# A cross attention and six attention and feed-forward layers on one core: last rotary product ahead of the inverse norms, bias products and first projections in the mixing stage, output units in the draining steps

## The chip, the core and the metric

One core of a Trainium2 chip (trn2) runs the whole program. The metric is the device time of one execution, in microseconds (us). All tensors are float32; matrix products of weights are split in a high and a low part of a shorter float type, which are multiplied separately and summed.

## The reference, cut to what matters

64 sequences of 64 tokens, 128 channels: 4096 tokens, 32 rows of tiles of 128.

```python
x = x + xattn(layernorm(x), ctx, ctx, gates, outnorm)      # 4 heads, gated, scan over the sequence
y = layernorm(x)
for i in range(6):                                         # 16 heads of 64, windows of 32
    q, k, v = split(shift(y) @ Wqkv[i])
    q, k = l2norm(q) * qs[i], l2norm(k) * ks[i]
    q, k = q*cos*scale + rotate_half(q)*sin*scale, k*cos/scale + rotate_half(k)*sin/scale
    y = softmax(8 * q @ k.T + band) @ v @ Wo[i] + y
    a, gate = split(layernorm(shift(y), g[i], b[i]) @ W1[i] + b1[i])
    y = a * gelu(gate) @ W2[i] + b2[i] + y
x = x + y
```

The l2 norm needs one inverse square root per head and token. The layernorm's shift `b[i]` passes through `W1[i]` as a constant, the bias products: `W1[i].T @ b[i]`, added to `b1[i]` once for all layers.

## The kernel before

Each engine has its own program, and semaphores order them. There are four parts.

**Gates and scan.** Loads of x and the context by SyncE (L306 to L327), their layernorm, transposes and gate products, then a scan over the sequence of the gates: TensorE transposes its inputs (L670, L671) and waits for VectorE's scan, with `warm(4)` (four products without use, L533) in each of two waits.

**Mixing, in 8 units of 512 tokens** (loop `i` from -2 to 9 on ACT and DVE). TensorE forms `weight_rows`, `mixing_scores`, `mixed_values` (L634) and transposes the normalised result to `xT` (`x1_transposes`, L646; ScalarE copies it out, L1023). `x1_mean` and the rate of unit u come from VectorE and ScalarE (L1404, L999, L1014); GpSimd scales and centres (L380 to L403). Between the transposes of units 6 and 7 stand 12 warm-up products. On VectorE the band and the rotary tables `tabs` (L1423, L1424) are made at `i == UNITS`, the last but one turn.

**Six layers of 16 pairs.** One step takes 256 tokens (4 sequences), two tiles `a` (0, 1) of 128: `project` (six outputs u, L706 to L708: high by high, high by low, low by high), `sum_squares` (ScalarE squares L1055, VectorE reduces L1435), `rotary` (L1445 cosine, L1448 sine, from PSUM), `newton_ops` (L1450 to L1475: nine dependent operations that turn the sums of squares into `rinv`), `rotary_sum` (L434, GpSimd), `scale_qk` (L443, GpSimd), `transposes` (L718), `scores` (L735), softmax, `prob_transposes` (L748), `values` (L766), `out_product` (L779) and the feed-forward (`ffn_up` L808, `ffn_hidden` L1543, `ffn_down` L821, `ffn_residual` L1552). They are pipelined over up to five pairs by hand: step k works on the projections of pair k and on the scores of pair k-1, the feed-forward of k-3 and k-4. All steps have one fixed order, as written in each engine's `step(k, q, L)`; unrolled for the first steps of a layer, then a loop, and an outer loop over layers 1 to 5. The norm chain, for instance, is one dependent row on VectorE, near the end of `step`:

```python
                rotary(k, 1, 2)
                sum_squares(k, 1, 3)
                newton_ops(k)
                rotary(k, 1, 3)
                ffn_hidden(k - 3, 0)
```

`bias_products_at` (72 matmul instructions of one column each, L577) stands in step 1 of layer 0 ahead of the transposes of pair 0; VectorE adds them (L1295 to L1308) and TensorE waits for that (`vec_ready`).

**The end.** Four draining steps (q from 16 to 19) finish the last pairs; then TensorE transposes eight units of xT back (L873 to L879), VectorE adds them to `xtok` (L1626), and SyncE stores each unit (L346).

Of the kernel before, what the change touches and what calls it, by code (L numbers as in the profile page):

```python
# [68 lines left out]
def transformer_program(nc, x, ctx_in, wgate, bgate, outnorm, wqkv, qscale, kscale, wo, w1, w2, vec,  # L69
                        rot_c, band_c, causal_c, out):  # L70
    with ExitStack() as stack:
# [19 lines left out]
        WOB, CEB, DNB = O1, T0, P[2]  # L91

# [78 lines left out]
        cT = [early_c[u // 4][:, (u % 4) * 512:(u % 4) * 512 + 512] for u in range(UNITS)]  # L171
        xlT = [xT[:, u * 512:(u + 1) * 512] for u in range(UNITS)]
# [99 lines left out]

        def since(eng, signal, count):

            if not isinstance(count, int) or count > 0:
                eng.wait_ge(signal, count)
# [25 lines left out]
        def _(sp):  # L302
# [11 lines left out]
            sp.dma_start(w_raw[:], wqkv[0]).then_inc(ld_wqkv, 16)  # L314
# [7 lines left out]
            sp.dma_start(vecs_all[:], vec).then_inc(ld_vec, 16)  # L322
            sp.dma_start(w1_raw[:], w1[0]).then_inc(ld_w1, 16)
            for layer in range(1, DEPTH):
                sp.dma_start(w1_all[layer], w1[layer]).then_inc(ld_bias, 16)
# [25 lines left out]
        def _(pool):  # L351
# [60 lines left out]
            def stationary_lo(p, a, j):  # L412

                if not live(p):
                    return
# [11 lines left out]
            def rotary_sum(p, a, u):  # L427

                if not live(p):
# [64 lines left out]
            for i in range(UNITS + 2):  # L494
                output_scale(i - 1)
                first_residual(i - 1)
                normalise_x1(i - 2)
                centre_x1(i - 1)
                if i < 6:
                    split_lo(0, i)  # L500
            for q in range(3):
                step(q, q, 0)
# [12 lines left out]
        def _(pe):  # L515
# [48 lines left out]
            def bias_products_at(q, L, *before):  # L564

                if not opening(q, 1) or not isinstance(L, int) or L > 0:
                    return
                free(pe, before)
# [3 lines left out]
                for layer in range(DEPTH):  # L572
                    shift = vecs_all[:, layer * NVEC + 1:layer * NVEC + 2]
                    for part in range(2):
                        for c in range(3):
                            o, j = part * FF + c * 128, 6 * layer + 3 * part + c
                            last = mm(TURN[0][0][0:FCH[c], j:j + 1], w1_all[layer][:, o:o + FCH[c]], shift, start=True, stop=True)  # L577
                last.then_inc(bias_mm, 1)
                pe.wait_ge(vec_ready, 1)
# [41 lines left out]
            def mixed_values(u):  # L621
# [7 lines left out]
                since(pe, h_normed, u)  # L629
                since(pe, h_squared, u)  # L630
                for c in range(16):
                    for b in range(2):
                        o = (c % 8) * 33
                        last = mm(OT[c // 8][HALVES[b], o:o + 33], gexp[u % 3][HALVES[b], c * 64:(c + 1) * 64],  # L634
                                  vst[HALVES[b], 16 * u + c, :], start=True, stop=True)
                last.then_inc(mixed_mm, 1)

            def x1_transposes(u):
# [6 lines left out]
                for k in range(4):  # L645
                    last = nc.tensor.transpose(TP[0][:, k * 128:(k + 1) * 128], centred[u % 2][:, k * 128:(k + 1) * 128],  # L646
# [19 lines left out]

            pe.wait_ge(gates_kept, 2 * UNITS)
            warm(4)
# [3 lines left out]

            pe.wait_ge(scan_step, 7)
            warm(4)
# [4 lines left out]
            for i in range(UNITS):  # L679
# [12 lines left out]
            def project(p, a, u, first, L, *before):  # L692

                if not live(p):
                    return
                n = 2 * p + a
                if u == 0:
                    pe.wait_ge(xs_ready, n + 1)
                if a == 0 and first:
                    pe.wait_ge(whi_done, 6 * L + u + 1)  # L700
                    pe.wait_ge(wlo_done, 6 * L + u + 1)
                free(pe, before)
                bk = UNIT[a][u]
                xh, xl = (t[:, a * TOK:(a + 1) * TOK] for t in (xs_hi, xs_lo))
                wh, wl = (t[:, WCOL[u]:WCOL[u] + 512] for t in (w_hi, w_lo))
                mm(bk[:], xh, wh, start=True, stop=False)  # L706
                mm(bk[:], xh, wl, start=False, stop=False)  # L707
                mm(bk[:], xl, wh, start=False, stop=True).then_inc(qkv_mm, 1)  # L708

            def transposes(p, a, u, *before):  # L710
# [3 lines left out]
                n, bk = 2 * p + a, TURN[a][u]  # L714
                free(pe, before)
# [107 lines left out]

            def step(k, q, L):
# [4 lines left out]
                bias_products_at(q, L, [(rope_done, k - 1, 8 * k)])  # L829
# [29 lines left out]
                values(k - 1, 1, [(ot_evac, k - 1, 2 * k - 1)])  # L859

# [12 lines left out]
            for k in range(UNITS):  # L873
                pe.wait_ge(ffn_done, PAIRS)
                if k >= 2:
                    pe.wait_ge(end_add, k - 1)
                for j in range(4):
                    o = (4 * k + j) * 128
                    last = nc.tensor.transpose(QKV[k % 2][:, j * 128:(j + 1) * 128], xT[:, o:o + 128], ident[:])  # L879
                last.then_inc(end_mm, 1)  # L880
# [3 lines left out]
        def _(act):  # L884
# [82 lines left out]
            def mixed_square(u):  # L967
# [5 lines left out]
                for k in range(2):  # L973
                    last = fn(hsq[:, 8 * k:8 * k + 8, 0:XD], g3(OT[k][:, 0:264], 33)[:, :, 0:XD], ACT.Square)
# [43 lines left out]
            def keep_x1(u):  # L1018
# [4 lines left out]
                nc.scalar.copy(xT[:, tiles(u)], TP[0][:]).then_inc(x1_kept, 1)  # L1023
# [10 lines left out]
            def stationary_hi(p, a, j, settled):  # L1034

                if not live(p):
# [11 lines left out]
            def square_qk(p, a, u):  # L1048

                if not live(p):  # L1050
# [163 lines left out]
            for i in range(-2, UNITS + 2):  # L1214
                x1_rate(i - 2)
                weights_exp(i + 2)
# [7 lines left out]
                mixed_rate(i)  # L1224
                if i == 6:
# [17 lines left out]
        def _(dve):  # L1243
# [51 lines left out]
            def add_biases_at(q, L):  # L1295

                if not opening(q, 1) or not isinstance(L, int) or L > 0:
                    return
                biases = vecs_all[:].rearrange("p (l v) -> p l v", v=NVEC)[:, :, 3:9]
                shifts = TURN[0][0][:, 0:6 * DEPTH].rearrange("p (l v) -> p l v", v=6)  # L1300
# [61 lines left out]
            def mixed_size(u):  # L1362
# [6 lines left out]
                size = [g3(OT[k][:, 0:264], 33)[:, :, XD] for k in range(2)]  # L1369
# [17 lines left out]
            def mixed_norm(u):  # L1387
# [5 lines left out]
                for k in range(2):  # L1393
                    last = tt(g3(hmix[:, k * 256:(k + 1) * 256], XD), g3(OT[k][:, 0:264], 33)[:, :, 0:XD],
# [19 lines left out]
            for i in range(-2, UNITS + 2):  # L1414
                mixed_norm(i - 1)
                weighted_scores(i)
                x1_variance(i - 2)
                x1_sum_of(i - 1)
                mixed_size(i)
                mixed_sum(i)  # L1420
                if i == UNITS:
                    dve.wait_ge(ld_tab, 16 * 8)
                    v.tensor_copy(g3(band[:], S), mid(band_f[:], 8))  # L1423
                    tt(tabs[:], rot_base[:], scales[:, 0, :, :].rearrange("p a b -> p (a b)"),  # L1424
                       ALU.mult).then_inc(tabs_ready, 1)


            def sum_squares(p, a, u):

                if not live(p):  # L1430
# [6 lines left out]
            def rotary(p, a, u):  # L1437

                if not live(p):
# [231 lines left out]
```

## Time and profile before

| | |
|---|---|
| median of 3 runs | 2926.07 us (2922.95 to 2927.67) |
| profiled execution | 2925.66 us, span 2923.9 us |
| busy: PE, DVE, ACT, POOL | 97%, 92%, 79%, 81% of the span |
| mean granted TensorE clock | 0.984 |

PE is TensorE's matmuls, PEld its weight loads, DVE VectorE, ACT ScalarE, POOL GpSimd, SP SyncE. Times in a timeline are counted from the span's start. What stands in square brackets after an instruction is the idle time of its engine just before it, and what ended it. An operation `o<-ident,arena` writes tile group o and reads the two others; `x12` is the number of merged instructions.

### The profile page before, as it was taken

The numbers are of one execution on the slowest core, as the hardware profiler recorded it, in microseconds if no ns is written. First come the engines' busy times: TensorE is split into PE (matmuls) and PEld (weight loads), VectorE is DVE, ScalarE is ACT, GpSimd is POOL, SyncE is SP. The second block draws the span as 40 slices with busy tenths as digits, with TensorE's granted clock in tenths as the row PEclk, the third lists the DMA queues.
The fourth block names the chain that finished last, engine by engine and source line by source line (L and its number), as shares of the span: only waits on it lengthen the run. The fifth ranks groups of instructions, "written<-read, shape, count | busy, mean of one in ns | idle before, by whom it ended". The sixth has DMA issues, their size and how long they took to land.

```text
span 2923.9 us, 107356 instructions
## 1 busy us (share of the span) xinstructions
PE 2822.6 (97%) x38755; PEld 2289.1 (78%) x38755; DVE 2682.8 (92%) x4723; ACT 2308.3 (79%) x4230; POOL 2362.8 (81%) x2207
## 2 busy tenths in 40 slices
PE   7789999999999999999999999999999999999998
PEld 3567888878888878888878888878888877888886
DVE  5569999999999999999999999999999999999995
ACT  3447888888888888888878888888888887888885
POOL 2568888888888888888888888888888888888883
PEclk9779999999999999999999999999999999999999
DMA  4000000000000001000000000000000000000001
GB/s 134 24 1 2 1 0 0 0 14 26 1 0 0 0 2 38 2 0 0 0 2 14 26 0 0 0 1 14 26 0 0 0 0 15 5 1 0 0 0 30
DMA packets 22939, 27.89 MB, mean 10 GB/s; under 512 B 6465, under 2 KB 19777, under 8 KB 21953
## 3 DMA queue, kind: packets, MB, share of 16 engines
q1 hardware_dynamic: 22720, 24.99, 2.7%
q8 instruction: 136, 2.23, 0.3%
q14 instruction: 83, 0.67, 0.1%
HBM read 22.89 MB, written 2.10 MB: 9 GB/s over the span
## 4 chain that ended last, share of the span: by engine, by line
PE 89%; DVE 4%; issue 3%; ACT 2%; POOL 1%; DVEq 0%; ACTq 0%; POOLq 0%
PE o L779 11%; PE s L735 7%; PE o L766 7%; PE o L718 6%; PE s L748 6%; PE p L718 6%; PE p L808 5%; PE p L706 5%; PE p L707 4%; PE p L708 4%; PE p L821 4%; PE s L808 3%; PE t L706 2%; PE o L706 2%; PE o L707 2%
## 5 line engine op out<-in xcount | busy, mean ns | idle before, releaser
L434 POOL TENSOR_TENSOR arena<-arena 128x512 f32<-128x512 f32 x768 | 974.6, 1286 | 52.1 <-POOL xs_lo L423 44.3
L443 POOL TENSOR_TENSOR arena<-arena,rinv 128x512 f32<-128x512 f32 x768 | 778.4, 1045 | 185.2 <-DVE rinv L1474 185.2
L1435 DVE TENSOR_REDUCE ss<-sq 128x8 f32<-128x512 f32 x768 | 498.5, 669 | 1.8 <-ACT sq L1055 1.6
L452 POOL TENSOR_TENSOR es<-es,sinv 128x1024 f32<-128x1024 f32 x192 | 365.5, 1904 | 128.0 <-DVE sinv L1515 127.2
L1083 ACT ACTIVATE es<-es 128x1024 f32<-128x1024 f32 x192 | 203.8, 1061 | 252.6 <-DVE es L1498 247.4
L779 PE MATMUL o<-oT,wo_s 128*128 128x256 f32 x1536 | 358.0, 386 | 0.0
L779 PEld LDWEIGHTS o<-oT,wo_s 128*128 128x128 f32 x1536 | 284.7, 190 | 41.5
L706 PE MATMUL p<-w_hi,xs_hi 128*128 128x512 f32 x576 | 289.0, 502 | 5.8 <-DVE arena L1448 4.3
L1489 DVE TENSOR_REDUCE smax<-s 128x16 f32<-128x1024 f32 x192 | 229.4, 1195 | 49.9 <-PE s L735 49.7
L1092 ACT COPY pT<-s 128x1024 f32<-128x1024 f32 x192 | 194.8, 1015 | 72.8 <-PE s L748 70.5
L718 PEld LDWEIGHTS p<-ident,arena 128*128 128x128 f32 x1536 | 192.2, 142 | 59.0 <-POOL arena L443 4.2
L718 PE MATMUL o<-ident,arena 128*128 128x128 f32 x1536 | 236.7, 277 | 1.4 <-ACT kT L1074 0.5
L718 PE MATMUL p<-ident,arena 128*128 128x128 f32 x1536 | 232.6, 274 | 4.0 <-POOL arena L443 1.7
L1506 DVE TENSOR_REDUCE ssum<-es 128x16 f32<-128x1024 f32 x192 | 233.2, 1215 | 2.8 <-ACT es L1083 2.7
L1498 DVE TENSOR_TENSOR es<-s,smax 128x1024 f32<-128x1024 f32 x192 | 232.9, 1213 | 0.2
L735 PEld LDWEIGHTS s<-kT,qT 64*64 64x64 f32 x12288 | 197.3, 135 | 43.5 <-issue 43.5
L707 PE MATMUL p<-w_lo,xs_hi 128*128 128x512 f32 x576 | 229.0, 398 | 0.0
L708 PE MATMUL p<-w_hi,xs_lo 128*128 128x512 f32 x576 | 226.8, 394 | 0.0
L766 PE MATMUL o<-pT,vt 64*64 64x64 f32 x12288 | 223.8, 222 | 0.0
L735 PE MATMUL s<-kT,qT 64*64 64x64 f32 x12288 | 223.6, 221 | 0.0
L718 PEld LDWEIGHTS o<-ident,arena 128*128 128x128 f32 x1536 | 182.7, 141 | 48.3 <-POOL arena L443 4.0
L766 PEld LDWEIGHTS o<-pT,vt 64*64 64x64 f32 x12288 | 197.4, 135 | 22.3 <-issue 19.6
(226 smaller groups left out, 7271.4 us busy)
## 6 DMA issues: line engine op xcount, KB each, us to landing
w_raw<-in_wqkv SPq DMA_DIRECT2D x6, 1536.0 KB, 7.0
wo_s<-in_wo SPq DMA_DIRECT2D x6, 512.0 KB, 3.6
out_x<-xtok SPq DMA_DIRECT2D x8, 256.0 KB, 3.0
w_raw<-in_w SPq DMA_DIRECT2D x6, 341.0 KB, 3.8
xtok<-in_x SPq DMA_DIRECT2D x3, 512.0 KB, 7.1
arena<-in_ctx SPq DMA_DIRECT2D x3, 512.0 KB, 7.3
w_s<-in_w SPq DMA_DIRECT2D x6, 192.0 KB, 3.5
oT<-in_w SPq DMA_DIRECT2D x3, 341.0 KB, 6.8
```

What stands on the lines that cost most here:

```text
L434: gps.tensor_tensor(ad[:, c, :], cr[:, c, :], ur[:, c, :], ALU.add).then_inc(add_done, 1)
L443: gps.tensor_tensor(g3(ad[:, c, :], DH), g3(ad[:, c, :], DH), bc(rinv[:, 8 * c:8 * c + 8], DH), ALU.mult).then_inc(rv_done, 1)
L452: gps.tensor_tensor(g3(es[:, a, :], S), g3(es[:, a, :], S), bc(sinv[:, a, :], S), ALU.mult).then_inc(pn_ready, 1)
L706: mm(bk[:], xh, wh, start=True, stop=False)
L707: mm(bk[:], xh, wl, start=False, stop=False)
L708: mm(bk[:], xl, wh, start=False, stop=True).then_inc(qkv_mm, 1)
L718: last = nc.tensor.transpose(bk[:, k * 128:(k + 1) * 128], ad[:, 4 * a + u, k * 128:(k + 1) * 128], ident[:])
L735: last = mm(SC[h][HALVES[x], c:c + 64], qT[HALVES[h], a, K, s * 64:s * 64 + 64], kT[HALVES[h], a, K, s * 64:s * 64 + 64], start=False, sto ...
L766: last = mm(OT[s][HALVES[h], K * 64:K * 64 + 64], vt[HALVES[s], a, hd * DH:(hd + 1) * DH], pT[HALVES[s], a, c:c + 64], start=True, stop=True)
L779: last = mm(WOB[:, 0:256], wo_s[:, k, :], oT[:, k, :], start=(k == 0), stop=(k == 7))
L808: last = mm(UPB[c][0:FCH[c], (1 - gate) * 256:(2 - gate) * 256], w1_s[:, o:o + FCH[c]], fxn[:], start=True, stop=True)
L1435: v.tensor_reduce(ss[:, 8 * c:8 * c + 8], g3(sq[:, u, :], DH), AX_X, ALU.add).then_inc(ss_red, 1)
```

## The change

1. On VectorE the last rotary product of a pair, `rotary(k, 1, 3)`, stands ahead of `newton_ops(k)`.
2. `bias_products` take the place of the warm-ups: layers 0 and 1 ahead of the scan, layer 2 in it, layers 3 to 5 between the transposes of units 6 and 7. The sums lie in the upper columns of a score bank.
3. The first four projections of pair 0 (`hoisted=True`) and their squares, rotary products and sums stand in the mixing stage: two projections after the transposes of unit 5, two after those of unit 6. Units 5 to 7 use another bank for their transposes, the last mixed unit two others.
4. The tables are made at `i == UNITS - 4`, and the loads of w1 and the vectors stand ahead of `wqkv`'s.
5. The end units 0 to 2, 3 to 5 and 6 stand in the second, third and fourth draining step; unit 7 alone follows. `END` names the two banks.

```diff
+        LAST_MIX, LAST_X1 = (S0, S1), P[2]
+        END = (O0, S0)
+        ENDING = {1: (0, 3), 2: (3, 6), 3: (6, 7)}
+        shift_sums = SC[1][:, 448:448 + 6 * DEPTH]
...
-            sp.dma_start(w_raw[:], wqkv[0]).then_inc(ld_wqkv, 16)
+            sp.dma_start(vecs_all[:], vec).then_inc(ld_vec, 16)
+            sp.dma_start(w1_raw[:], w1[0]).then_inc(ld_w1, 16)
...
-            def bias_products_at(q, L, *before):
+            def bias_products(first, end):
...
-                for layer in range(DEPTH):
+                for layer in range(first, end):
...
-                pe.wait_ge(vec_ready, 1)
...
+            bias_products(0, 2)
             pe.wait_ge(gates_kept, 2 * UNITS)
-            warm(4)
             pe.wait_ge(scan_step, 4)
...
+            bias_products(2, 3)
             pe.wait_ge(scan_step, 7)
-            warm(4)
             weight_rows(0)
...
+            pe.wait_ge(g_exp, UNITS)
+            pe.wait_ge(x1_kept, UNITS - 3)
+            pe.wait_ge(h_normed, UNITS - 1)
+            pe.wait_ge(h_squared, UNITS - 1)
+            for u in range(2):
+                project(0, 0, u, True, 0, hoisted=True)
             x1_transposes(UNITS - 2)
-            pe.wait_ge(x1_kept, UNITS - 1)
-            warm(12)
+            for u in range(2, 4):
+                project(0, 0, u, True, 0, hoisted=True)
+            bias_products(3, DEPTH)
             x1_transposes(UNITS - 1)
-            pe.wait_ge(tabs_ready, 1)
-            pe.wait_ge(x1_kept, UNITS)
...
+            def end_units(first, end):
+                pe.wait_ge(ot_evac, 2 * PAIRS)
+                pe.wait_ge(pt_evac, 2 * PAIRS)
+                for u in range(first, end):
+                    pe.wait_ge(ffn_done, PAIRS - NQUAD + 2 * u + 2)
+                    since(pe, end_add, u - 1)
...
                 values(k - 1, 1, [(ot_evac, k - 1, 2 * k - 1)])
+                end_units_at(q, L)
...
-            for k in range(UNITS):
-                pe.wait_ge(ffn_done, PAIRS)
...
+            end_units(UNITS - 1, UNITS)
...
             for i in range(-2, UNITS + 2):
                 x1_rate(i - 2)
+                if i == UNITS:
+                    square_qk(0, 0, 0, hoisted=True)
+                    square_qk(0, 0, 1, hoisted=True)
...
+                if i == 5:
+                    stationary_hi(0, 0, 0, None, hoisted=True)
+                    stationary_hi(0, 1, 0, None, hoisted=True)
+                if i == UNITS:
+                    square_qk(0, 0, 2, hoisted=True)
+                    square_qk(0, 0, 3, hoisted=True)
...
+            def first_chunk(u):
+                rotary(0, 0, u, hoisted=True)
+                sum_squares(0, 0, u, hoisted=True)
             for i in range(-2, UNITS + 2):
                 mixed_norm(i - 1)
                 weighted_scores(i)
                 x1_variance(i - 2)
+                if i == UNITS:
+                    dve.wait_ge(tabs_ready, 1)
+                    first_chunk(0)
                 x1_sum_of(i - 1)
+                if i == UNITS:
+                    first_chunk(1)
                 mixed_size(i)
                 mixed_sum(i)
-                if i == UNITS:
+                if i == UNITS - 4:
...
+            first_chunk(2)
+            first_chunk(3)
+            add_biases()
...
                 sum_squares(k, 1, 3)
+                rotary(k, 1, 3)
                 newton_ops(k)
-                rotary(k, 1, 3)
                 ffn_hidden(k - 3, 0)
+                end_adds_at(q, L)
...
-            for k in range(UNITS):
-                dve.wait_ge(end_mm, k + 1)
...
+            end_adds(UNITS - 1, UNITS)
```

## Rows read from the trace of the kernel before

**Rows 1.** The page's chain that ended last, by engine.
```profile
PE 89%; DVE 4%; issue 3%; ACT 2%; POOL 1%; DVEq 0%; ACTq 0%; POOLq 0%
```

**Rows 2.** Windows: busy time (count) of PE, PEld, DVE, ACT, POOL; granted clock; DMA share, GB/s.
```profile
168.00:172.00 4.00, 4.00 (x23) 4.00 (x23) 0.00 (x0) 0.00 (x0) 4.00 (x4) 0.50 0.00 0
400.00:450.00 50.00, 49.85 (x682) 41.18 (x681) 47.96 (x82) 40.65 (x77) 43.62 (x40) 1.00 0.00 0
```

**Rows 3.** Timeline of PE around pair 0: start, length, line, tile, count, idle before and releaser.
```profile
131.93 1.12 PE L646 MATMUL t<-ident,es 128*128 128x128 f32 x4 [6.27 <-POOL es L403]
...
150.01 0.77 PE L706 MATMUL p<-w_hi,xs_hi 128*128 128x512 f32 x1 [4.07 <-DVE arena L1448]
...
165.11 2.44 PE L577 MATMUL p<-vecs_all,w_raw 128*128 128x1 f32 x12 [3.01 <-DVE arena L1448]
...
171.96 6.98 PE L577 MATMUL p<-vecs_all,oT 128*128 128x1 f32 x36
...
179.63 1.11 PE L718 MATMUL p<-ident,arena 128*128 128x128 f32 x4 [0.69 <-DVE vecs L1308]
```

**Rows 4.** Timeline of DVE, norms of one pair in the steady loop, same columns.
```profile
424.96 1.20 DVE L1461 TENSOR_TENSOR nwt<-nwt 128x64 f32<-128x64 f32 x1
...
427.49 0.22 DVE L1474 SCALAR_TENSOR_TENSOR rinv<-nwt 128x64 f32<-128x64 f32 x1
...
427.63 0.68 DVE L1445 TENSOR_TENSOR arena<-p,tabs 128x512 f32<-128x512 f32 x1
```

**Rows 5.** Timeline of POOL, the steady step and the fifth step of layer 1.
```profile
424.73 1.33 POOL L434 TENSOR_TENSOR arena<-arena 128x512 f32<-128x512 f32 x1 [0.28 <-POOL xs_lo L423]
...
427.89 6.06 POOL L443 TENSOR_TENSOR arena<-arena,rinv 128x512 f32<-128x512 f32 x6 [1.82 <-DVE rinv L1474]
...
708.26 1.29 POOL L434 TENSOR_TENSOR arena<-arena 128x512 f32<-128x512 f32 x1 [0.31 <-DVE arena L1448]
```

**Rows 6.** Timeline of PE at the boundaries of layers 1 and 2.
```profile
595.65 0.50 PE L706 MATMUL t<-w_hi,xs_hi 128*128 128x512 f32 x1 [0.30 <-issue]
...
599.38 0.65 PE L718 MATMUL p<-ident,arena 128*128 128x128 f32 x4 [1.21 <-DVE arena L1448]
...
1051.74 0.49 PE L706 MATMUL t<-w_hi,xs_hi 128*128 128x512 f32 x1 [3.90 <-DVE arena L1448]
```

**Rows 7.** Timeline of DVE at the boundary of layer 1.
```profile
597.80 0.23 DVE L1474 SCALAR_TENSOR_TENSOR rinv<-nwt 128x64 f32<-128x64 f32 x1
```

**Rows 8.** Timeline of DVE, norms in the fifth step of layer 1.
```profile
708.72 0.88 DVE L1455 TENSOR_SCALAR ss<-ss 128x64 f32<-128x64 f32 x1
...
711.42 0.23 DVE L1474 SCALAR_TENSOR_TENSOR rinv<-nwt 128x64 f32<-128x64 f32 x1
```

**Rows 9.** Timeline of PE, first transposes of a pair: steady step, fifth step of layer 1.
```profile
429.74 0.60 PE L718 MATMUL p<-ident,arena 128*128 128x128 f32 x4
...
712.98 0.65 PE L718 MATMUL p<-ident,arena 128*128 128x128 f32 x4
```

**Rows 10.** Timeline of PE, the scan's transposes.
```profile
54.11 0.33 PE L670 MATMUL o<-ident,arena 128*128 128x128 f32 x1 [0.39 <-DVE arena L1332]
```

**Rows 11.** Timeline of DVE, mean of unit 7 and the last norm operation of pair 0.
```profile
130.91 0.69 DVE L1404 TENSOR_REDUCE fh<-xtok 128x4 f32<-128x512 f32 x1 [2.12 <-POOL xtok L387]
...
163.63 0.23 DVE L1474 SCALAR_TENSOR_TENSOR rinv<-nwt 128x64 f32<-128x64 f32 x1
```

**Rows 12.** Timeline of PE in the tail.
```profile
2908.14 1.03 PE L808 MATMUL s<-fxn,w_s 128*128 128x256 f32 x4
...
2913.31 1.09 PE L879 MATMUL p<-ident,xT 128*128 128x128 f32 x8 [0.58 <-DVE xT L1552]
```

**Rows 13.** Timeline of DVE in the tail.
```profile
2908.85 0.48 DVE L1543 SCALAR_TENSOR_TENSOR fh<-p,vecs,fh 128x256 f32<-128x256 f32 x1 [1.34 <-ACT fh L1149]
...
2912.77 0.48 DVE L1552 SCALAR_TENSOR_TENSOR xT<-p,vecs,xT 128x256 f32<-128x256 f32 x1 [1.72 <-PE p L821]
...
2918.51 1.29 DVE L1626 TENSOR_TENSOR xtok<-p,xtok 128x512 f32<-128x512 f32 x2 [0.22 <-PE p L879]
```

More of the change, by code:

```diff
@@ L271, in live, with ahead @@
             return not isinstance(p, int) or 0 <= p < PAIRS
+        def ahead(p, a=0, u=0):
+            return isinstance(p, int) and p == 0 and a == 0 and u < 4
         def since(eng, signal, count):
@@ L410, in split_lo, with stationary_lo @@
                 gps.tensor_tensor(w_lo[:, sl], w_raw[:, sl], w_hi[:, sl].bitcast(F32), ALU.subtract).then_inc(wlo_done, 1)
-            def stationary_lo(p, a, j):
-                if not live(p):
+            def stationary_lo(p, a, j, hoisted=False):
+                if not live(p) or (ahead(p) and not hoisted):
                     return
@@ L425, in stationary_lo, with rotary_sum @@
                 pool.wait_ge(xs_ready, n + 1)
-            def rotary_sum(p, a, u):
-                if not live(p):
+            def rotary_sum(p, a, u, hoisted=False):
+                if not live(p) or (ahead(p, a, u) and not hoisted):
                     return
@@ L576, in bias_products_at @@
                             o, j = part * FF + c * 128, 6 * layer + 3 * part + c
[L577 to L579 removed]
+                            last = mm(shift_sums[0:FCH[c], j:j + 1], w1_all[layer][:, o:o + FCH[c]], shift, start=True, stop=True)
+                if end == DEPTH:
+                    last.then_inc(bias_mm, 1)
             def weight_rows(u):
@@ L714, in transposes @@
                 n, bk = 2 * p + a, TURN[a][u]
+                if ahead(p, a, u) and u == 0:
+                    pe.wait_ge(x1_kept, UNITS)
+                    pe.wait_ge(vec_ready, 1)
                 free(pe, before)
@@ L1032, in split_hi, with stationary_hi @@
                 nc.scalar.copy(w_hi[:, sl], w_raw[:, sl]).then_inc(whi_done, 1)
-            def stationary_hi(p, a, j, settled):
-                if not live(p):
+            def stationary_hi(p, a, j, settled, hoisted=False):
+                if not live(p) or (ahead(p) and not hoisted):
                     return
@@ L1046, in stationary_hi, with square_qk @@
                 nc.scalar.copy(late(xs_hi[:, half]), hi).then_inc(xs_half, 1)
-            def square_qk(p, a, u):
-                if not live(p):
+            def square_qk(p, a, u, hoisted=False):
+                if not live(p) or (ahead(p, a, u) and not hoisted):
                     return
@@ L1412, in x1_variance, with sum_squares @@
                 v.tensor_reduce(y_var[u % 2], g3(x1sq, D), AX_X, ALU.add).then_inc(y_varied, 1)
[L1414 to L1420, printed above, removed]
-                if i == UNITS:
[L1422 to L1430, printed above, removed]
+            def sum_squares(p, a, u, hoisted=False):
+                if not live(p) or (ahead(p, a, u) and not hoisted):
                     return
@@ L1435, in sum_squares, with rotary @@
                 v.tensor_reduce(ss[:, 8 * c:8 * c + 8], g3(sq[:, u, :], DH), AX_X, ALU.add).then_inc(ss_red, 1)
-            def rotary(p, a, u):
-                if not live(p):
+            def rotary(p, a, u, hoisted=False):
+                if not live(p) or (ahead(p, a, u) and not hoisted):
                     return
@@ L1570, in new_vectors_at, with end_adds, end_adds_at @@
                 ts(vecs[:], vecs_all[:, bass.ds(L * NVEC, NVEC)], 1.0, None, ALU.mult).then_inc(vec_ready, 1)
+            def end_adds(first, end):
+                for u in range(first, end):
+                    dve.wait_ge(end_mm, u + 1)
+                    tt(xtok[:, tiles(u)], END[u % 2][:], xtok[:, tiles(u)], ALU.add).then_inc(end_add, 1)
+            def end_adds_at(q, L):
+                if isinstance(L, int) and L == DEPTH and q - NQUAD in ENDING:
+                    end_adds(*ENDING[q - NQUAD])
             def step(k, q, L):
-                add_biases_at(q, L)
                 new_tables_at(k, opening(q, 0), L)
```

111 lines of the change are left out of this document (65 added, 46 removed).

## The prediction

> **What bounds the kernel now.** I read the chain of waits first: TensorE carries 89% of the chain that ended last [rows 1]. So an edit on another engine counts only where TensorE waits for it. The windows say where that is. In steady state TensorE is busy for 49.85 of 50 us at a granted clock of 1.00 [rows 2]: the loop over the pairs has no gap to close. Outside it there are gaps. TensorE stood still for 6.27 us before x1's seventh unit, for 4.07 us before the fifth projection of pair 0, and then spent 13.8 us on bias products, the first transposes of pair 0 only starting at 179.63 [rows 3]; the bias products ran at a granted clock of 0.50, the lower (1.2 GHz) of the two levels, 1.2 and 2.4 GHz [rows 2].
>
> The timeline of VectorE then shows what the moved rotary product stands beside. One pair's inverse norms are nine dependent operations, 0.26 us from start to start, but one of the first three takes about 1.20 instead of 0.20 [rows 4]. GpSimd's rotary sum runs from 424.73 to 426.06 and the long operation ends at 426.16 [rows 4, 5]. At 708.72 it is the first operation that is long (0.88), and it ends at 709.60 where GpSimd's sum ended at 709.55 [rows 5, 8]. So the length is not the operation's own; it waits for GpSimd. The Trainium skill, page "SBUF — State Buffer", section "SBUF: two separate sides", says that VectorE and GpSimd share a pair of ports, locked for a whole instruction. The trace agrees: the late end is always the end of a GpSimd instruction.
>
> **Part by part.**
>
> *The last rotary product ahead of the norms.* Two operations of 0.68 us, 0.60 apart [rows 4], now come first, so taken by the count the inverse norms come 1.20 later. But the first norm operation then starts near 425.7, while GpSimd is still at its sum, and ends where the long one ended, 426.16. Eight others follow: the last begins 0.03+7x0.26 later and takes 0.22, so rinv ends at 428.23 instead of 427.71, +0.52. What waits for it is GpSimd's scaling (idle 1.82 before it [rows 5]), then TensorE's transposes. At the boundary of layer 1, where TensorE does wait, it starts 599.38, 1.35 after rinv's end at 598.03 [rows 6, 7]. In the steady step the transposes start at 429.74 [rows 9]; at the earliest they could after the edit at 428.23+1.35 = 429.58. A slack of 0.16 is left, so nothing is lost, and what VectorE gains (0.6 a step) buys nothing. Where there is no slack it costs: in the fifth step of layers 1 to 5 (one pattern, five times, one shown) rinv ends 711.65, transposes at 712.98, 1.33 later [rows 8, 9]. There GpSimd's sum is over at 709.55, the norms would start near 709.81 and end at 712.11, +0.46; part returns at a later wait, I take 0.4 each, +2.0. At the boundary of layer 1 GpSimd splits weights back to back and three more operations are blocked, +0.6. Three of the first pairs and the first draining step look like these, at 0.45 each +1.8. Sum **+4.4**; bounds +1 (only the five steps, half) and +8 (twice).
>
> *The four jumps.* At boundaries 2 to 5 TensorE stands 3.9 to 4.3 us, by the profile for this rotary product [rows 6]. I cost the edit at nothing there: at boundary 1 the same projection started at 595.65, 3.5 us ahead of that product's end (it follows rinv's end and takes 1.2 us), after 0.30 of issue only [rows 6, 7]. The code waits for an earlier product. The gap goes with the outer loop's jump back, which stays.
>
> *Bias products at the start.* 72 instructions (36 products) took 13.8 us, 0.195 each, at half clock [rows 2, 3]. Now 24 stand between the last gate transposes, which end at 52.3, and the scan's transposes at 54.11 [rows 10]: 2.35 us at full clock, +0.6; 4.7 at half, +2.9. I take +1.5, between the ends, since the work ahead of them runs at full clock and the products themselves were only seen at half. The next 12 (2.3 at half) fit in the 2.4 us that the scan's chain then leaves TensorE. But the weight rows that follow took 3.3 us at full clock and would run for a while at half; between 0 and +3.3 I take +1.8. The two dropped warm-ups were themselves hidden in waits. Sum **+3.3** (+0.6 to +6.2). The reordered loads cost nothing: SyncE only issues loads there, these are through before the scan begins, and the attention weights, now last, are first read in the mixing stage. The tables moved four units earlier stand ahead of a mixed normalise: **+0.6**.
>
> *Bias, first projections and the eighth unit.* Two projections, some 1.3 us each at half clock, fit in the idle 6.27 us [rows 3], nothing lost. Their rotary products and sum, 0.60x3 on VectorE, stand ahead of the mean of unit 7 at 130.91 [rows 11]: +0.84; two squares of 0.60 delay its rate on ScalarE: together y is normalised 1.25 later, at 137.84. Before, twelve warm-up products stood there and unit 7's transposes followed them at 138.3. Now two projections (to 135.6) and 36 bias instructions stand there: 3.5 us at full clock to 139.1, 7.0 at half to 142.6; the projections before them raise the clock as the warm-ups did, the products themselves did not hold it, so I take 141.3. Unit 7's transposes and copy (1.1 us) then let the fifth projection start at 142.4 (140.4 to 143.7) instead of 150.01 [rows 3]. From there to the end of the norms the order is as before: 13.85 us (150.01 to 163.86 [rows 3, 11]), +0.53 (1.20 later, but the one blocked operation of that chain, 0.87 long, is not blocked any more: -0.67), then 1.35 to the transposes: 158.1 instead of 179.63. The 14 us of bias and the 3.0 before it are gone from there. **-21.5** (-19.9 to -23.5; with the other unknowns -17 to -25).
>
> *The end units.* Seven of eight output units move into the draining steps; at the end 6.5 us of transposes and adds stood from 2913.31 to 2919.80 [rows 12, 13]. Each group of units has only two banks, so its third unit waits for an add, and on VectorE that add is queued behind the hidden product of the feed-forward. In the second draining step the hidden product ends at 2903.3 in the old times, the add (0.69) and four transposes (0.5) follow, and a feed-forward product that ran at 2901.6 starts at 2904.4, 2.8 later. In the third it holds back the one at 2908.14 [rows 12]: its add follows the hidden product at 2908.85 [rows 13], which is itself 2.6 later by then, so it starts at 2913.0 (+4.9). The last residual goes from 2912.77 [rows 13] to 2917.7, then 0.54 to the last unit's transposes (as from 2912.77 to 2913.31 [rows 12, 13]), 0.7 to its add and 0.7 for it: 2919.6. So -0.2, and -1.0 since the last store no longer queues behind others: **-1.2** (-5 if the waits fit in idle time, +1 if they queue further).
>
> **The sum**: +4.4+3.3+0.6-21.5-1.2 = -14.4, against the profiled execution (2925.66, 0.4 below the median of the runs) **2911.3**.
>
> **The rivals.**
>
> *Slower: the length stays with the norms.* If the long operation is not GpSimd's doing but comes with the chain, rinv is 1.20 late: 428.91+1.35 = 430.26 against 429.74 [rows 9], 0.52 a step. GpSimd idles 1.82 before the scale, so it can't make it up. On some 85 steps +44, with the other terms (-18.8 without the norms) about 2951. It decides from a slack of 0.16 on. Against it: the ends agree to 0.1 us, and two positions of the long operation [rows 4, 8]. For it: no row shows the chain standing elsewhere beside the same GpSimd work. Chance 0.08.
>
> By the rule of the Trainium skill named above, whichever starts first holds the ports; that leaves the first norm operation bound to the same GpSimd instruction and speaks against this rival.
>
> *The slack is used up by a little.* My slack is 0.16 with errors of about 0.1 on two sums, and scaling starts 0.5 later each step. If 0.1 to 0.3 a step is lost, +9 to +26: 2920 to 2937, slower or none. Chance 0.10.
>
> *The jumps are a real wait.* If TensorE did wait for the moved product at boundaries 2 to 5, four gaps shrink by up to 3.8: -15, 2896. Only the label speaks for it. Chance 0.04.
>
> *The clock holds over the bias products, or the end gains its 5 us.* Start +0.6 instead of +3.3, first projections 2.0 better: 2906.6; the end alone: 2907.5; both 2903. Chance 0.18.
>
> *The change doesn't do what it says:* the first chunk's work on ScalarE and VectorE could hold unit 7 so long that the fifth projection gains only half: about 2921, no change or just faster. Chance 0.05.
>
> The forecast itself has 0.55.
>
> **How the numbers follow.** Range: the bounds of the terms, combined rather than added, give some 8 either side; the lower end takes in the clock rival, 2902.5; the upper end goes to the near half of the small-slack case and half the gain lost, 2922. Left out: below, the jumps (0.04); above, the big loss (0.08) and the far part of the small one (0.06). A measurement of this kernel tells 0.2%, 5.9 us, from no change: faster is below 2920.2. Faster: forecast, clock and jumps, nearly all, 0.78. Same: near half of the small loss and half of the gain lost, 0.10. Slower: 0.12.
>
> **What would show it.** Right: in the steady step, the long norm operation is the first one, starts after the rotary product and ends with GpSimd's sum; TensorE still 49.8 of 50; first transposes of pair 0 near 158; TensorE idle in the last two draining steps, the last add's end near 2906.4 (2919.8 and the terms without the store). Wrong: a wait for GpSimd's scaling ahead of the transposes in every step; a chain of norms with the 1.2 us operation in its middle; a fifth projection after 145; gaps at boundaries 2 to 5 gone.

## The result and the profile after

The changed kernel takes 2911.93 us (median of 5 runs, 2910.81 to 2914.08) against 2926.07 of the kernel before (5 runs): a ratio of 0.9956, 95% interval 0.9941 to 0.9970. The profiled execution took 2911.37, its span 2909.6 against 2923.9, 14.3 less. The forecast was 14.4 less. The sum of the terms agrees; several of the terms don't.

The timeline of TensorE around pair 0, to be read against [rows 3]:

```profile
135.23 1.11 PE L685 MATMUL p<-ident,es 128*128 128x128 f32 x4 [3.76 <-POOL es L413]
...
138.51 3.95 PE L590 MATMUL s<-vecs_all,oT 128*128 128x1 f32 x36
...
142.32 1.09 PE L685 MATMUL p<-ident,es 128*128 128x128 f32 x4
...
143.07 0.78 PE L673 MATMUL p<-w_hi,xs_hi 128*128 128x512 f32 x1
...
157.72 0.63 PE L747 MATMUL p<-ident,arena 128*128 128x128 f32 x4 [3.43 <-DVE arena L1480]
```

The bias products now stand in front of unit 7's transposes, the fifth projection starts at 143.07 instead of 150.01, and the first transposes of pair 0 at 157.72 instead of 179.63, 21.9 earlier. From there on the lead shrinks: the first transposes of the last pair are only 11.7 us earlier than before. So 10.2 us went in between, and the windows show where:

```profile
58.00:60.00 2.00, 2.00 (x5) 0.90 (x4) 0.00 (x0) 0.00 (x0) 0.00 (x0) 0.50 0.03 8
138.50:142.30 3.80, 3.80 (x37) 3.79 (x36) 3.48 (x6) 0.99 (x3) 2.49 (x3) 0.92 0.00 0
400.00:450.00 50.00, 49.61 (x696) 40.62 (x689) 46.56 (x85) 43.07 (x79) 42.14 (x42) 1.00 0.00 0
850.00:900.00 50.00, 49.13 (x678) 40.71 (x676) 45.92 (x85) 43.53 (x79) 40.94 (x41) 1.00 0.00 0
```

The columns are those of [rows 2]. In layer 0 (400 to 450) TensorE is busy for 49.61 of 50 us, in layer 1 (850 to 900) for 49.13; in the kernel before it was 49.85 and 49.69. A steady step, from the first transposes of one pair to those of the next, takes 28.17 us in layers 1 to 5; it was 27.98. That is 0.18 or 0.19 in each of some eight or nine steps of a layer. The prediction had it unchanged.

VectorE's norms, against [rows 4], and GpSimd, against [rows 5]:

```profile
431.34 0.68 DVE L1480 TENSOR_TENSOR arena<-p,tabs 128x512 f32<-128x512 f32 x1
...
431.94 0.50 DVE L1513 TENSOR_SCALAR ss<-ss 128x64 f32<-128x64 f32 x1
...
434.25 0.23 DVE L1532 SCALAR_TENSOR_TENSOR rinv<-nwt 128x64 f32<-128x64 f32 x1
```

```profile
431.09 1.29 POOL L444 TENSOR_TENSOR arena<-arena 128x512 f32<-128x512 f32 x1 [0.28 <-POOL xs_lo L433]
...
434.66 3.05 POOL L453 TENSOR_TENSOR arena<-arena,rinv 128x512 f32<-128x512 f32 x3 [2.28 <-DVE rinv L1532]
```

The first norm operation starts at 431.94, behind the rotary product, takes 0.50 and ends at 432.44. GpSimd's sum ends at 432.38. One operation is blocked, the first, as foreseen, and only for what is left of GpSimd's instruction. The last ends at 434.48, and the first transposes of this pair come 1.66 later, at 436.14. In the steps where they do wait for the norms it is 1.27 (692.38 after 691.11, the fifth step of layer 1):

```profile
692.38 0.66 PE L747 MATMUL p<-ident,arena 128*128 128x128 f32 x4 [0.16 <-POOL arena L453]
```

So this is not where the steady step lost its 0.18. TensorE's timeline at the end of a step has it. The two rows are the last values of pair k-1 and the first projection of the next step, in the changed kernel and then in the kernel before:

```profile
885.37 1.16 PE L795 MATMUL o<-pT,vt 64*64 64x64 f32 x64
886.91 0.40 PE L673 MATMUL t<-w_hi,xs_hi 128*128 128x512 f32 x1 [0.38 <-issue]
```

```profile
905.40 1.16 PE L766 MATMUL o<-pT,vt 64*64 64x64 f32 x64
906.71 0.49 PE L706 MATMUL t<-w_hi,xs_hi 128*128 128x512 f32 x1
```

The values end at 886.53, the projection starts at 886.91. This 0.38 us gap, labelled "issue" (no wait that the profile shows), was 0.15 in the kernel before (906.71 after 906.56). The projection's second product then follows 0.09 closer, which leaves 0.14; the other 0.04 stands just ahead of the values. The gap stands where TensorE's inner loop jumps back to its start. Where the steps are written out one after another there is none.

The tail, against [rows 12, 13], in TensorE's and VectorE's timeline:

```profile
2890.71 0.63 PE L862 MATMUL o<-ident,xT 128*128 128x128 f32 x4 [1.37 <-DVE xtok L1636]
2891.17 1.03 PE L837 MATMUL s<-fxn,w_s 128*128 128x256 f32 x4
...
2899.65 0.63 PE L862 MATMUL s<-ident,xT 128*128 128x128 f32 x4 [0.90 <-DVE xtok L1636]
2900.12 1.03 PE L837 MATMUL s<-fxn,w_s 128*128 128x256 f32 x4
```

```profile
2904.75 0.48 DVE L1612 SCALAR_TENSOR_TENSOR xT<-p,vecs,xT 128x256 f32<-128x256 f32 x1 [1.72 <-PE p L850]
...
2906.16 0.69 DVE L1636 TENSOR_TENSOR xtok<-s,xtok 128x512 f32<-128x512 f32 x1 [0.27 <-PE s L862]
```

The third unit of a group waits for VectorE's add (1.37 and 0.90), and the feed-forward products behind it start at 2891.17 and 2900.12.

The account, from one profiled execution of each kernel (first row to last row add up to the difference of the spans):

| stretch | forecast | measured |
|---|---|---|
| start, up to unit 7's mixed values (120.99 to 124.23) | +3.9 | +3.2 |
| from there to the first transposes of pair 0 | -21.5 | -25.1 |
| from there to those of the last pair | +4.4 | +10.2 |
| draining steps, to the last output product | 0 | -1.6 |
| last output product to the end (27.92 to 26.92) | -1.2 | -1.0 |
| sum | -14.4 | -14.3 |

The -1.6 is not the change's: in the profiled execution of before the granted clock stood at 0.50 from 2879 to 2882, which the same stretch of other runs, changed or not, shows or doesn't (28.6 and 28.8 us for it in two of them, 27.1 in the others). Two other rows, the start and the first projections, also move by some us from one execution to the next, as the experiments show.

### The profile page after: what moved, and what is told of

It reads as the page before. It is cut to its first block, busy times and chain, and to the rows that moved or that the text cites. A ratio compares the mean times of both kernels' runs of the same rounds, so it can differ in the third digit from the quotient of the medians.

```text
span 2909.6 us, 107325 instructions
## 1 busy us (share of the span) xinstructions
PE 2805.4 (96%) x38735; PEld 2283.7 (78%) x38735; DVE 2612.4 (90%) x4723; ACT 2309.7 (79%) x4230; POOL 2357.9 (81%) x2207
## 4 chain that ended last, share of the span: by engine, by line
PE 82%; issue 6%; POOL 5%; DVE 5%; ACT 2%; POOLq 0%; ACTq 0%; DVEq 0%
PE o L808 11%; PE s L764 6%; PE o L795 6%; PE o L747 5%; PE p L747 5%; PE s L777 5%; PE p L837 5%; PE p L673 5%; PE p L674 4%; PE p L675 4%; PE p L850 4%; PE s L837 3%; PE o L673 2%; PE o L674 2%; PE o L675 2%
```

## The experiments

**What widened the gap at the jump?** Two theories were put against each other. Either the moved rotary product makes something late; or the loop stands at another place in TensorE's program. The second had a reason: the code of the loops is the same in both kernels, but the change takes 20 warm-up products (a weight load and a product each) out from ahead of them and puts 6 waits in, so that the loops stand 34 instructions nearer to the start. Padding of waits that are already met, two to an instruction, moves them without doing anything:

```diff
             for u in range(2):
                 project(0, 0, u, True, 0, hoisted=True)
+            for _ in range(2 * 34):
+                pe.wait_ge(const_made, 7)
             x1_transposes(UNITS - 2)
```

> Changed kernel with 34 TensorE instructions of waits that are already met, put into TensorE's idle time before unit 6's transposes, so that the loops over the pairs lie as far from the program's start as in the kernel before (the change had taken out 20 two-part warm-up products and put in 6 waits: 34 fewer). Nothing else differs. Position theory (the 0.38 us gap of TensorE at the inner loop's jump back in layers 1 to 5, 0.15 before, comes from where the loop stands in the program): the gap is 0.15 again, the steady step 27.98 instead of 28.17, the whole some 10 us faster, near 2902. Rotary theory (the gap is a late wait caused by the moved rotary product): gap 0.38, step 28.17, time 2912.

TensorE's timeline of the padded run, the end of the same step:

```profile
886.58 1.16 PE L797 MATMUL o<-pT,vt 64*64 64x64 f32 x64
887.88 0.49 PE L673 MATMUL t<-w_hi,xs_hi 128*128 128x512 f32 x1
```

0.14 us (887.88 after 887.74), and no idle time is noted. The step is 27.98, and from the fifth pair's first transposes to the last pair's the run takes 2580.5 instead of 2587.7. The time, 2908.35 (0.9945, 0.9929 to 0.9962), fell by less than expected (near 2902), and its interval overlaps that of the change; what tells the theories apart is the gap and the step. In this run the 36 bias instructions of the mixing stage took 6.83 us instead of 3.95, of which more below.

> Changed kernel with the last rotary product behind the inverse norms again; TensorE's program unchanged. Position theory: gap 0.38 and step 28.17 stay; only the fifth steps (0.3 each) and the first pairs come back, 1 to 4 us, time 2908 to 2911. Rotary theory: gap 0.15, step 27.98, time near 2901.

```diff
                 sum_squares(k, 1, 3)
-                rotary(k, 1, 3)
                 newton_ops(k)
+                rotary(k, 1, 3)
```

TensorE's timeline again, the first projection of a step:

```profile
887.57 0.40 PE L673 MATMUL t<-w_hi,xs_hi 128*128 128x512 f32 x1 [0.38 <-issue]
```

With the rotary product back in its old place the gap is still 0.38 and the step 28.15. The rotary theory falls. The time is 2910.15 (0.9947, 0.9930 to 0.9964), as expected. From the fifth pair on the run takes 2585.0, 2.7 less than the change, and another 1.8 less in the first pairs (0.6 to 0.7 of that is clock, as the padded runs with the moved product show the same saving): by this run the moved product costs some 3.9.

> Kernel before with the last rotary product ahead of the inverse norms and nothing else. Position theory: gap 0.15 and step 27.98 stay, VectorE's blocked norm operation shrinks from 1.2 to 0.5, time +1 to +4 us against before (2927 to 2930). Rotary theory: gap 0.38, step 28.17, time near 2936. Lengths that stay with the norms (the rival of the prediction): one operation of 1.2 us in the chain again and 0.5 us more a step, near 2970.

The same two lines exchanged the other way, in the kernel before. VectorE's norms:

```profile
419.15 0.68 DVE L1448 TENSOR_TENSOR arena<-p,tabs 128x512 f32<-128x512 f32 x1
419.75 0.48 DVE L1455 TENSOR_SCALAR ss<-ss 128x64 f32<-128x64 f32 x1
```

The blocked operation is the first and shrinks to 0.48, the gap is 0.14, the step 27.98; from the fifth pair on 2579.9 against 2577.5, +2.4. The rival of lengths that stay with the norms is out. The time, a ratio of 0.9993 (0.9984 to 1.0003), doesn't show the 1 to 4 us more that were expected, in part because step 1 began earlier. In the kernel before, the bias products wait 3.01 us for this same rotary product of pair 0 [rows 3]. Moved ahead of the norms, it lets them follow the last projection at once. TensorE's timeline of this run:

```profile
161.79 1.36 PE L577 MATMUL p<-vecs_all,w_raw 128*128 128x1 f32 x12
```

That is 12.15 us after the fifth projection (149.64 in this run) instead of 15.10. In the kernel before, the exchange alone thus gains some 3 us there, about what it costs in the layers; in the changed kernel the bias products no longer stand there, and only the cost is left.

Four more places of the loops, all with the same padding lines (17 of it in the changed kernel; 30, 94 and 222 in the kernel before, in TensorE's idle time before unit 6's transposes):

> Kernel before with 30 TensorE instructions of met waits in its idle time before unit 6's transposes: the loops then stand 64 instructions from where the changed kernel has them. Position theory, if what matters repeats every 64 instructions or a divisor of that: gap 0.38 in layers 1 to 5, step 28.17, time near 2936. If it repeats over more, or rotary theory: gap 0.15, time 2926.

> As the run with 34 instructions of padding, with 17. Position theory says only that the gap at the jump depends on the place: 0.15 or 0.38 or a value between, one for all layers 1 to 5, and the step is 27.98 plus what the gap has over 0.15. Anything else that moved with the padding (a longer start) would show ahead of the loop only.

> Kernel before with 94 TensorE instructions of padding: the loops stand 128 instructions from where the changed kernel has them. If what matters repeats every 128 instructions: gap 0.38 and step 28.17 in layers 1 to 5; otherwise 0.15 and 27.98.

> Kernel before with 222 TensorE instructions of padding: 256 instructions from the changed kernel's place. If what matters repeats every 256 instructions (or every 128, see the other run): gap 0.38 and step 28.17 in layers 1 to 5, some 8 us more than the loops of before; otherwise 0.15. The padding may reach past the idle time and cost a few us ahead of the loops.

Their times are 2923.78 (0.9992 to 1.0011 of the kernel before), 2906.23 (0.9944, 0.9927 to 0.9960), 2924.62 and 2943.52, the last two one run each. In the last the padding outgrew the idle time (first transposes of pair 0 at 193.48, 13.9 later than in the kernel before), and from the fifth pair on it takes 2584.8, 7.3 more. Gap and step are medians over six steps of each of layers 1 to 5; the place is counted in TensorE's instructions ahead of the loops, from that in the kernel before:

| run | place | gap, us | step, us |
|---|---|---|---|
| kernel before | 0 | 0.15 | 27.98 |
| changed | -34 | 0.38 | 28.17 |
| norms first | -34 | 0.38 | 28.15 |
| warm-ups in the scan (below) | -28 | 0.15 | 28.00 |
| changed, 17 of padding | -17 | 0.15 | 27.98 |
| changed, 34 of padding | 0 | 0.14 | 27.98 |
| before, 30 of padding | +30 | 0.14 | 27.98 |
| before, 94 of padding | +94 | 0.15 | 27.99 |
| before, 222 of padding | +222 | 0.38 | 28.17 |

The two runs on the tail below, also at -34, have 0.38 and 28.17 as well. The last row decides. TensorE's timeline of that run, in the kernel before with nothing else changed, the first projection of a step:

```profile
892.10 0.40 PE L708 MATMUL t<-w_hi,xs_hi 128*128 128x512 f32 x1 [0.38 <-issue]
```

The place -34 and the place +222, 256 instructions apart, have the same gap. (In layer 0 both alternate between 0.14 and 0.18 or 0.19, but so does -28, which is good in layers 1 to 5.) Places 64 (+30) and 128 (+94) apart from -34 don't have it. The Trainium skill, page "Advanced Engine Details and Errata", section "ISA Cache", gives instruction cache lines of 16 KB, 256 instructions; two places 256 apart that behave alike agree with that, though no third was measured.

The trace shows which instruction is late. These are the first weight load of a step and its product in the kernel before, then the weight load in the changed kernel, whose product starts at 886.91 (above), and that of the last run, whose product starts at 892.10:

```profile
906.70 0.19 PEld L706 LDWEIGHTS t<-w_hi,xs_hi 128*128 128x128 f32 x1 [0.28 <-issue]
906.71 0.49 PE L706 MATMUL t<-w_hi,xs_hi 128*128 128x512 f32 x1
```

```profile
886.66 0.19 PEld L673 LDWEIGHTS t<-w_hi,xs_hi 128*128 128x128 f32 x1 [0.27 <-issue]
```

```profile
891.85 0.19 PEld L708 LDWEIGHTS t<-w_hi,xs_hi 128*128 128x128 f32 x1 [0.27 <-issue]
```

The jump itself costs the same at every place: the first weight load starts some 0.36 us after the last values' last product does, in all runs. At the good places the product starts 0.01 behind its weight load, at -34 and +222 it starts 0.25 behind. Nor is code loaded again there: the trace records transfers of instructions, and between 774 and 985 us, in layer 1's steady steps of the changed kernel, it has none, with the gap at each jump. Why the product comes late at these places, and how many places are like them, stays open.

**The start.** The account says +3.2 for the part up to unit 7's mixed values. The windows show a granted clock of 0.50 in the weight rows (58 to 60 above), where it was 1.00. Is it the third layer's products in the scan?

```diff
-            bias_products(2, 3)
             pe.wait_ge(scan_step, 7)
+            warm(4)
...
-            bias_products(3, DEPTH)
+            bias_products(2, DEPTH)
```

> Changed kernel with the third layer's bias products taken out of the scan and put with those of layers 3 to 5, and four warm-up products back in their place. If the start's +3.2 us is the clock (the weight rows at 0.56 instead of 1.00): the weight rows take 3.3 to 4 us instead of 6.2, the mixing stage ends 2 to 2.8 earlier, and 12 more products at its end cost 1.3 to 2.3: net 0 to -1.5. If it is the delay of the products themselves: 0.5 earlier at most, net +1 to +2. The loops move by 8 instructions: the gap at the jump tells of that place too.

Three windows of this run (columns as above), then the four warm-ups in TensorE's timeline:

```profile
52.00:54.00 2.00, 2.00 (x22) 1.98 (x22) 0.82 (x4) 0.71 (x2) 0.00 (x0) 1.00 0.00 0
56.00:58.00 2.00, 1.92 (x6) 0.53 (x6) 1.22 (x6) 0.00 (x0) 0.00 (x0) 0.50 0.00 0
58.00:60.00 2.00, 2.00 (x4) 0.84 (x4) 0.00 (x0) 0.00 (x0) 0.00 (x0) 0.50 0.00 0
```

```profile
56.08 1.89 PE L551 MATMUL o<-identb 128*128 128x512 bf16 x4 [1.03 <-DVE arena L1384]
```

This missed: after the first 24 bias instructions the clock is at 0.50 from 56 on all the same; the four warm-ups themselves run at half (1.89 us; 1.04 in the kernel before) and don't lift it before the weight rows. The 48 instructions at the end then took 9.1, and pair 0's first transposes came at 163.39. The time, 2908.40 (0.9948, 0.9931 to 0.9965), owes what it gained to the loops' place (2580.5 from the fifth pair on, the change 2587.7). So the third layer's products in the scan are not the cause. That the first 24 are isn't shown either, as the kernel before, which has no bias products there and both sets of warm-ups, can do the same. Its run with 94 of padding, whose start is unchanged:

```profile
56.00:58.00 2.00, 2.00 (x5) 0.71 (x5) 0.00 (x0) 0.00 (x0) 0.00 (x0) 0.50 0.00 0
58.00:60.00 2.00, 2.00 (x4) 0.57 (x2) 0.00 (x0) 0.00 (x0) 0.00 (x0) 0.50 0.00 0
```

The first weight rows take 3.40 us in two profiles with the start of before, 4.18 and 4.22 in two others and 5.55 in this one; in the eight of the changed kernel and its variants they take 5.41 to 6.03. So the change makes the half clock the rule, and the +3.2 is what it costs against an execution of before that was spared: from the end of the gate transposes to unit 7's mixed values it is 68.7 to 71.3 us with the old start and 71.4 to 72.0 with the new one.

**The bias products' price at the end of the mixing stage** was read from all runs with the change's 36 bias instructions (18 products): 3.95 and 4.06 us in two, 6.83 in five. The window of the run with the norms first, beside that of 138.5 to 142.3 above:

```profile
138.20:144.80 6.60, 6.60 (x37) 6.60 (x36) 3.18 (x6) 0.99 (x3) 4.71 (x4) 0.50 0.01 2
```

A granted clock of 0.50 against 0.92, in the same instructions.

**The tail.**

> Changed kernel with all eight end units behind the draining steps again, in their two new banks. As predicted for the end units (worth -1.2 with the waits for banks, measured -1.0 in the trace): no wait for an add in the draining steps, last residual 5.3 us earlier, but 6.5 us of transposes and adds behind it, the span from the last output product to the end some 1 us longer, time +1. If the units were free in the draining steps: +5 to +6.

```diff
-        ENDING = {1: (0, 3), 2: (3, 6), 3: (6, 7)}
+        ENDING = {}
...
-            end_units(UNITS - 1, UNITS)
+            end_units(0, UNITS)
```

(VectorE's adds likewise.) The last residual follows the last output product by 16.79 us, as in the kernel before; the change needs 22.07. From that product to the end it is 27.07 against 26.92 of the change. So moving seven units is worth 0.15 by these two profiles, and whether it is worth anything isn't shown: the time from the last add to the end alone was 4.07 to 5.20 in the five profiles with the tail of before. The rest of the 1.0 comes from the looser wait: before, all units waited for the last pair, now each waits for its own pairs, and the transposes of the first two units no longer wait for the last residual. The time is 2912.67 (0.9969, 0.9956 to 0.9981).

> Changed kernel with the end units grouped 2, 2, 3 and 1 instead of 3, 3, 1 and 1, so that no group of the second and third draining step needs a bank a second time. If the third unit's wait for an add that is queued behind the hidden product is what the gain was lost to: the feed-forward products of the last pairs start 0.9 after their old times instead of 2.9 and 5.3, the last residual some 3.5 us earlier, two units more behind it, time -2.5 against the change. If the transposes themselves delay: less than 1 us.

```diff
-        ENDING = {1: (0, 3), 2: (3, 6), 3: (6, 7)}
+        ENDING = {1: (0, 2), 2: (2, 4), 3: (4, 7)}
```

The second unit of the first group and what follows it, in TensorE's timeline; then the last residual and the last add in VectorE's:

```profile
2889.47 0.60 PE L862 MATMUL s<-ident,xT 128*128 128x128 f32 x4
2889.91 1.03 PE L837 MATMUL s<-fxn,w_s 128*128 128x256 f32 x4
```

```profile
2901.96 0.48 DVE L1612 SCALAR_TENSOR_TENSOR xT<-p,vecs,xT 128x256 f32<-128x256 f32 x1 [1.72 <-PE p L850]
...
2904.51 0.68 DVE L1636 TENSOR_TENSOR xtok<-s,xtok 128x512 f32<-128x512 f32 x1
```

The next feed-forward product starts right behind the second unit (2889.91, no wait), 0.9 after its old time counted from the last output product; in the change it was 2.9. The last residual (2901.96 in VectorE's timeline) comes 18.54 after that product, 3.5 earlier than in the change, as expected. The last add ends at 2905.19. Two more units stand behind the residual (3.23 to the last add's end, 2.10 in the change) and two more stores (3.41 to the end, 2.75), so it is 25.18 from the last output product to the end: 1.7 less than the change, where 2.5 were expected. The time, 2910.57 (0.9957, 0.9941 to 0.9974), doesn't show it; the bias products took 6.83 us in this run's profile.

**Together.**

> Changed kernel with three of the findings together: 17 instructions of padding (gap 0.15), the last rotary product behind the inverse norms, end units in groups of 2, 2, 3 and 1. From the padded run's span of 2904.7: 2.4 less over the layers and 1.2 in the first pairs for the order of the norms, 1.75 for the groups: span 2899.4, time near 2901. If the parts did not add, 2903 or more.

The core's span and mean granted clock:

```profile
core 0: 2897.8 us, clock 0.987
```

2900.08 us (0.9922, 0.9909 to 0.9936; the change 0.9956, 0.9941 to 0.9970), faster than the kernel before and than the change. The gap is 0.14 and the step 27.98; from the fifth pair on it takes 2577.8, against 2577.5 in the kernel before and 2579.9 in the run with 17 of padding, which differs there by the order of the norms alone: 2.1 for the order in this pair.

## Why the prediction came out right, and where it was wrong

**The order of the norms.** The mechanism held: the chain starts behind the rotary product, its first operation is held by the same GpSimd instruction, and nothing in the steady step waits for it. The slack was larger than 0.16: the limit from rinv to the transposes is 1.27 and not 1.35, and 1.66 was there. It costs where I put it, in the fifth steps (+0.32 each, 0.19 of it back in the next), at the boundary of layer 1 (+0.45 over two steps), in the last pair (+0.48), and in the first pairs. Forecast +4.4; the run with only the order undone gives 2.7 from the fifth pair on and 1.1 to 1.2 before; two other pairs of runs give 2.1 and 2.4 for the first.

**The step that failed: "nothing is lost" in the steady step.** The slack of the norms did hold, but I weighed nothing else that could change the step. The loop's code was untouched, its place was not. Taking out the warm-ups shifted it by 34 instructions, to a place where the first product after the jump back comes 0.23 later, and that is worth 7.2 to 7.8 us over five layers (2587.7 against 2580.5 and 2579.9). My sum had no such term. The rival "the slack is used up by a little" named the right size for a step, 0.1 to 0.3, but for another cause, which the second run excludes.

**The first projections and bias products.** Mechanism right, size off: -25.1 in this execution for -21.5. I took 5.7 us for the 36 instructions, between the ends 3.5 and 7.0; they took 3.95 here and 6.83 in five other runs, and with 6.83 (the run with 17 of padding) the term is -20.9. Both ends of my bound occur, and the value between them doesn't. Another 1.1 us came from the rest of step 0, which was quicker, and 0.35 from the fifth projection, which doesn't wait for unit 7's copy.

**The start.** +3.2 for +3.9, with weight rows at half clock as foreseen, but again by terms that cancel: the bias products delayed the weight rows by 0.7 and not 1.5, the weight rows lost 2.6 and not 1.8, and the earlier tables cost nothing where 0.6 was forecast (51.64 us from unit 0's to unit 7's mixed values, 51.65 before). That the bias products are what lowers the clock isn't shown, as an execution with the start of before had it too.

**The end units.** The two waits came as worked out (2.9 and 5.3 us late for 2.8 and 4.9), and it is -1.0 for -1.2, of which the moved units themselves account for 0.15.

**The four jumps of the outer loop** stayed: 3.7 to 4.0 us, although the rotary product is now done by 1026.9 and the projection starts at 1032.86 (before, 0.04 us lay between them); the label is now "issue":

```profile
1032.86 0.79 PE L673 MATMUL t<-w_hi,xs_hi 128*128 128x512 f32 x1 [4.03 <-issue]
```

So the gap goes with the jump, as forecast, and the rival of a real wait is out. The trace has one 16 KB transfer of instructions in each of the four gaps, in both kernels, here from 1029.7 to 1031.0.

So the number was met by misses that cancel, which is luck. The layers came out 5.8 us above their term (7.5 for the place, while of the norms' 3.9 only 2.7 show, since the first four steps of before ran 1.7 longer in its profile than in its padded runs, 110.2 for 108.4 to 108.5). Against that stand 3.6 more from the first projections, 1.6 of a clock dip in the profile of before and 0.7 at the start.

## What to carry to other kernels

Price an edit that adds or removes instructions ahead of a loop as a shift of that loop too: compare the gap at the jump back in the traces of before and after, and if it moved, try some padding, before looking for a wait that isn't there. A long operation in a chain on VectorE that ends with a GpSimd instruction costs only what is left of that instruction, so work that is not blocked can stand ahead of it; whether that helps depends on what waits for the chain's end. Units moved into a drain need a bank each in their group; whether putting their adds ahead of what they queue behind would do as well was not tried.

## What the runs showed of the hardware that was not expected

- The jump back of TensorE's inner loop leaves a gap of 0.14 to 0.15 us or one of 0.38, by the loop's place in the program, and two places 256 instructions apart behave alike (-34 and +222). What comes late is the first product, 0.25 behind its weight load instead of 0.01.
- The outer loop's four jumps back leave 3.7 to 4.3 us each, in both kernels, with one 16 KB transfer of instructions in each gap.
- The same 36 bias instructions, behind the same work, ran at a granted clock of 0.92 and 0.89 in two runs (3.95 and 4.06 us) and of 0.50 in five (6.83). In the scan the clock stood at 0.50 from 56 us on in the run with four warm-up products there, which took 1.89 us instead of 1.04, and it did so in one execution with the start of before.
- VectorE's blocked operation ends 0.05 to 0.10 us after GpSimd's instruction, whichever operation it is (432.44 after 432.38; [rows 4, 5, 8]). This agrees with the lock that the Trainium skill, page "SBUF — State Buffer", section "SBUF: two separate sides", describes.
